# The second batch's threshold rounds, one slot later in an expert feed-forward pipeline

## The diff under test

Rounds of the second batch were in slots 2 to 16 (counted from 0 over all columns), their counts in slots 3 to 16 and 18. They are now in slots 3 to 17, their counts in slots 4 to 18. `CHOICE_AT` is 18 in both, so all that follows the rounds keeps its slots.

```diff
-        ROUNDS_AT = tuple(range(2, KF + 1))
+        ROUNDS_AT = tuple(range(3, KF + 2))
         assert len(ROUNDS_AT) == ROUNDS
-        COUNTS_AT = tuple(q + 2 if q == KF else q + 1 for q in ROUNDS_AT)
+        COUNTS_AT = tuple(q + 1 for q in ROUNDS_AT)
         CHOICE_AT = COUNTS_AT[-1]
         VALS_AT = CHOICE_AT + 4
```

## The program it belongs to

```python
# x (2, 2048, 512); 8 experts, each takes the k = 512 tokens of a batch with the highest probability
x = x + xattn(layernorm(x), ctx, Wq, Wk, Wv, Wo, bo)
xn = layernorm(x)
probs = softmax(einsum('ntd,ed->nte', xn, gate_w))
g, m = top_k(probs.transpose(0, 2, 1), k)          # per batch and expert
h = gelu(einsum('nekd,edf->nekf', xn[batch_idx, m], w1))
h = einsum('nekf,efd->nekd', h, w2)
x = x + zeros.at[batch_idx, m].add(g[..., None] * h)
```

## Baseline

| | before |
|---|---|
| time, median of 3 | 1730.43 us (1727.31 to 1730.91) |
| profiled execution: its time, its span | 1729.0 us, 1727.3 us |
| TensorE matmul busy | 1689.9 us (98%) |
| VectorE busy | 1084.1 us (63%) |
| ScalarE busy | 823.4 us (48%) |
| granted TensorE clock, 375 to 475 us | 1.00 |
| TensorE's waits between 345 and 475 us | 1 (for `cnt`, L559) |
| one later round on VectorE (L528 to L559) | 446.88 to 448.68 us |

### Its profile

How to read it: one execution, slowest core, us unless ns; L and a number is a source line. 1 busy time by engine, 2 the same in 40 slices (tenths; PEclk the granted TensorE clock), 3 DMA queues, 4 the chain that set the end, 5 groups by cost and what they waited for, 6 DMA issues and landing times.

```text
span 1727.3 us, 23439 instructions
## 1 busy us (share of the span) xinstructions
PE 1689.9 (98%) x8702; PEld 1439.9 (83%) x8702; DVE 1084.1 (63%) x1988; ACT 823.4 (48%) x1916; POOL 349.1 (20%) x475
## 2 busy tenths in 40 slices
PE   7999999799999999999999999999999999999997
PEld 7799999777888888888888888888888888888886
DVE  4355688577776665766676667656655765575563
ACT  3478777543333334444454445444544544454441
POOL 2133333300113031400070006001600250031002
PEclk9899999899999999999999999999999999999999
DMA  3133345242434252521161116112511341132003
GB/s 128 50 123 106 138 149 194 98 134 98 122 118 130 95 146 98 133 87 49 50 135 61 49 51 145 60 63 62 134 50 49 74 122 50 49 80 67 25 1 49
DMA packets 76661, 156.38 MB, mean 91 GB/s; under 512 B 4453, under 2 KB 5633, under 8 KB 76553
## 3 DMA queue, kind: packets, MB, share of 16 engines
q1 hardware_dynamic: 62217, 121.38, 20.5%
q0 software_dynamic: 14336, 33.56, 9.9%
HBM read 121.37 MB, written 33.55 MB: 90 GB/s over the span
## 4 chain that ended last, share of the span: by engine, by line
PE 96%; DVE 2%; ACT 1%; issue 0%; DMA 0%; POOL 0%; SPq 0%; DVEq 0%; ACTq 0%
PE ps L1945 10%; PE ps L1944 10%; PE ps L1946 10%; PE ps L1923 9%; PE ps L1922 9%; PE ps L1924 9%; PE ps L1099 4%; PE ps L1103 4%; PE ps L1101 4%; PE ps L1837 4%; PE ps L1838 3%; PE ps L1839 3%; PE ps L1824 3%; PE ps L1825 3%; PE ps L1826 3%; PE ps L1881 1%
## 5 line engine op out<-in xcount | busy, mean ns | idle before, releaser
L1944 PE MATMUL ps<-v2h,hhS 128*128 128x512 f32 x768 | 300.5, 391 | 0.0
L1946 PE MATMUL ps<-v2h,hlS 128*128 128x512 f32 x768 | 298.9, 389 | 0.0
L1945 PE MATMUL ps<-v2l,hhS 128*128 128x512 f32 x768 | 298.9, 389 | 0.0
L1922 PE MATMUL ps<-Th,Wh 128*128 128x512 f32 x672 | 261.4, 389 | 0.0
L1923 PE MATMUL ps<-Tl,Wh 128*128 128x512 f32 x672 | 261.4, 389 | 0.0
L1924 PE MATMUL ps<-Th,Wl 128*128 128x512 f32 x672 | 261.4, 389 | 0.0
L1377 POOL DMA_INDIRECT out_dram<-YS,tok_idx x48 | 81.1, 1689 | 805.6 <-DVE YS L1731 797.2
L1497 ACT ACTIVATE v2h<-w_raw 128x512 fp32r<-128x512 f32 x96 | 57.5, 623 | 308.6 <-PE ps L1946 308.6
L1731 DVE SCALAR_TENSOR_TENSOR YS<-ps,tok_gate,YS 128x512 f32<-128x512 f32 x144 | 106.8, 750 | 132.1 <-PE ps L1946 132.1
L1946 PEld LDWEIGHTS ps<-v2h,hlS 128*128 128x128 f32 x768 | 144.1, 188 | 30.0
L1944 PEld LDWEIGHTS ps<-v2h,hhS 128*128 128x128 f32 x768 | 144.2, 188 | 29.5
(11 more groups left out here) (245 smaller groups left out, 3580.9 us busy)
## 6 DMA issues: line engine op xcount, KB each, us to landing
w_raw<-in_L_ffn_w_dram SPq DMA_DIRECT2D x80, 1024.0 KB, 5.5
XB<-in_x_dram SPq DMA_DIRECT2D x16, 512.0 KB, 4.1
XR<-in_x_dram SPq DMA_DIRECT2D x16, 512.0 KB, 6.2
out_dram<-X SPq DMA_DIRECT2D x16, 512.0 KB, 4.9
xn_rows<-XN SPq DMA_DIRECT2D x16, 512.0 KB, 5.2
w_raw<-in_L_xattn_Wq_dram SPq DMA_DIRECT2D x1, 1024.0 KB, 8.4
wo_sb<-in_L_xattn_Wo_dram SPq DMA_DIRECT2D x2, 512.0 KB, 9.7
w_raw<-in_L_xattn_Wk_dram SPq DMA_DIRECT2D x1, 768.0 KB, 5.4
```

The lines of the kernel that those rows point to most:

```text
L1922: nc.tensor.matmul(ps[:, bank, :], wh, th, start=(idx in OPENS and k == 0), stop=False, **go_on)
L1944: nc.tensor.matmul(ps[:, bank, :], th, wh, start=(t == 0), stop=False)
L1945: nc.tensor.matmul(ps[:, bank, :], th, wl, start=False, stop=False)
L1946: last = nc.tensor.matmul(ps[:, bank, :], tl, wh, start=False, stop=(t == GF - 1))
```

## Measured

New time over old: 0.9984, so close to no change.

| | before | after |
|---|---|---|
| time, median of 20 runs each | 1727.99 us (1725.77 to 1731.17) | 1725.36 us (1723.59 to 1727.08) |
| ratio, 95% interval | | 0.9984 (0.9977 to 0.9991) |
| profiled execution: its time, its span | 1729.0, 1727.3 us | 1724.36, 1722.6 us |
| TensorE's waits for a count from 335 us on | 1 of 3.73 us | 3, together 2.5 us |

What follows compares the result with a forecast made beforehand. TensorE was taken to bound the kernel in these slots. The turn's 2.3 us given back less the fourth slot's 5.7 us gained makes -3.4 us, so 1727.0 us was predicted, range 1723.5 to 1730.8.

Steps and rivals of the forecast that it cites:

- That TensorE sets the pace there: From the fourth slot on, TensorE bounds the kernel, idle only for one 3.73 us wait; its net gain reaches the end.
- The front: First column's fourth slot: the 3.7 us wait and 2.6 us of low clock go, 0.6 us of wait stays; 5.7 us gained.
- The clock's term: Behind the fourth slot's wait: granted clock 0.52 for 5.4 us, said to cost 2.4 to 2.6 us; 2.6 used.
- That the low clock came from the idle time: Behind the fourth slot's wait: the 0.52 clock follows TensorE's idle time, so it goes with the wait; 2.6 us.
- The turn: At the column's turn, counts behind two bare up projections wait 1.2 and 1.1 us for VectorE; together 2.3 us given back.
- The way to the other side: Clock falls in both turn waits, 2.5 us each, and stays low at the front: +4.1 us, 1734.5 us; slower 0.06.

## Afterwards

### Why the prediction was right

The main cause of the gain: in the kernel before, TensorE stood idle for 3.73 us in the first column's fourth slot, with projections ready to run, because the sum of the first threshold round stood ahead of them in its order and VectorE, at work without a pause from 354.15 to 361.71 us, delivered the round late. The change asks for that sum one slot later. The stretch from that slot's first matmul to the next slot's down projection fell from 15.03 to 9.49 us. The change then gave back 2.52 us at the turn of the column, where two up projections follow each other without a down one and the next two sums now stand behind each of them, earlier than VectorE can deliver. That leaves 3.0 us in the traces and about 2.8 us in the times (ratio 0.9984, interval 0.9977 to 0.9991).

- **That TensorE sets the pace there, and that what it gains reaches the end.** Right. Behind the turn neither trace has a wait of TensorE, the distance of 4.70 us between them stays the same to the last instruction, and 1.65 us of it was there before the changed part, where the code is the same and only the granted clock differed (mean of 319 to 356 us: 0.77 before, 0.82 after).
- **The front: 3.7 us of wait and 2.6 us of low clock gone, 0.6 us of wait left, together 5.7 us.** Right, at 5.5 us: the wait that is left measured 0.52 us. The clock's term was a little large: the down projection behind the wait took 5.13 us (362.25 to 367.38) and takes 2.85 us now (356.65 to 359.50), so 2.3 us. The 2.6 us came from a window of 5.4 us that also held the lookup, which hardly slows (0.43 us before, 0.42 us now).
- **That the low clock came from the idle time.** Assumed in the prediction, shown by experiment: with 14 matmuls whose result nothing reads in the wait, and nothing else changed, the granted clock behind it was 1.00 in place of 0.52, the stretch was 2.39 us shorter, and the ratio 0.9980. The Trainium skill says this in "TensorE: Matmul & The Clock Gate", section "What's actually happening": the array's clock goes from 2.4 to 1.2 GHz when the engine has been idle. The trace of the kernel before agrees, since from 363 to 366 us, behind the wait, the granted clock was 0.50, that is 1.2 GHz (matmuls 0.43 us apart in place of 0.23).
- **The turn: two new waits of 1.2 and 1.1 us.** Right, at 1.04 and 0.91 us in the profile's count of idle time; start to start the stretch grew by 2.52 us against the 2.3 us of the sum, which was a little small. With the seventeenth slot's round again two slots away from its count, the stretch was back at 5.63 us and the kernel at 0.9971 (0.9958 to 0.9984) of the time before.
- **The way to the other side, 1734.5 us: the clock falls in each of the two new waits at the turn and stays low at the front.** It did not fall: the clock was 1.00 from 440 to 446 us in the changed kernel. Even waits of 0.44 and 1.37 us within 5.6 us, in the kernel that moved only the first count behind the down projection, left it at 1.00. The sum for this way counted 3.2 us of the wait as gone, where 3.7 less 0.6 is 3.1.
- **The time, 1727.0 us against 1725.36 measured.** Most of the distance is the starting point: the three runs of before that the sum began from had a median of 1730.43 us, the twenty beside the changed kernel 1727.99 us. The difference was forecast as 3.4 us and measured as about 2.8 in the times and 3.0 in the traces: the front was taken 0.2 us too high (5.7 for 5.5) and the turn 0.2 us too low (2.3 for 2.5).

That VectorE's rounds were moved was needed only in part. With VectorE's order untouched and the one count behind the down projection of its slot, the kernel took 0.9971 (0.9962 to 0.9980) of the time before, and its trace was 3.9 us shorter from that slot on: less is won at the front than by the change, but nothing is given back at the turn. With the first round put back and all the others left moved, it took 1.0012 (1.0003 to 1.0021), 2.3 us longer from that slot on.

### What to carry to other kernels

On an engine that works in order, ask of each small instruction that depends on another engine what stands behind it: put it behind work that is ready, at the latest place where its result still comes in time. Moving a whole chain of such instructions by a step moves its end too; look there for the stretch with the least work between two of them. A wait of TensorE should be priced with the low clock behind it, where the trace shows one (here 3.7 us of wait and 2.3 us more). And a difference of some microseconds between two traces should be split at the first instruction that the change touches: here 1.65 of the 4.7 us lay ahead of it.

### What the runs showed of the hardware

Not every wait costs clock, and the same wait does not always cost the same, as the granted clocks of these traces show. In the attention of the kernel before, 2.13 us of idle time (up to 318.71 us) and 16 small matmuls were followed by a granted clock of 0.54 from 319.3 to 321.0 us, and the eight transposes there took 1.83 us. In the changed kernel the same code had the same 2.13 us of idle time, yet the clock stayed at 1.00 until 320.7 us and the eight took 1.04 us; it was low only in and behind the next wait. In the kernel with the 14 added matmuls it fell at about 319.2 us, before that same idle time had ended at 319.37. Waits of 1.04 and 0.91 us with 12 matmuls between them left the clock at 1.00. What decides between the two outcomes of the 2.13 us is not shown here. In program order the matmuls stay as written: with the count ahead of the lookup and the down projection, none of these started during 3.73 us, though their inputs were there (the last of the lookup's, the comparison on VectorE, ended at 357.51 us). The Trainium skill states this too, in "TensorE: Matmul & The Clock Gate", section "Step-by-step: what each phase is for": only weight loads are pulled ahead, "The MATMULs themselves stay in program order". The traces agree with the part on matmuls.
